# Norms, shift and first projections of a local-attention layer moved into the stage before it and into its own first tiles

## The edit

The norm pieces of the whole batch pair are replaced by pieces of a half batch (`half_out`, `half_in`, `out_stats`, `half_norm`, `half_xn`, `half_rstd`, `half_res`) that exist in the kernel already. The first batch is joined nine to seven parts ahead of the last pass instead of at that pass's part 20; its output norm, residual, input norm, transposes, shift, the projections of tiles 0 and 1, their squares, rotations and norms are placed in the last pass. Tile 0's queries and keys are transposed just before the last pass is turned back. The last two chunks are joined as a pair. The second batch's output norm and input norm are pieces of tiles 0 to 5 of the first layer, with a copy of the transposed output into `xn` so that the bank comes free. Loads move ahead, the memsets shrink to the rows that are read, the whole `hT` memset becomes two columns, `d_sq` gets a buffer of its own, and the arena is laid out anew. GpSimd computes rstd by a power instead of ScalarE's square root.

```diff
+LAST = NPARTS * (SEQS - 1)
 # TensorE
-            def c_join(c):
...
+            def first_batch(c):
+                if c == LAST - 9:
+                    join_turn(0, 0)
+                    join_turn(1, 1)
+                if c == LAST - 7:
+                    join(0, 2)
+                    pe.wait_ge(s_c_neg, SEQS)
+                    join(1, 3)
+                if c == LAST - 4:
+                    for g in range(HALF):
+                        pe.wait_ge(s_c_yc, g + 1)
+                        half_out(2, 0, g, g)
+                if c == LAST + 11:
+                    half_in(3, 0, 0, 2)
+                if c == LAST + 13:
+                    half_in(3, 0, 1, 3)
+                if c == LAST + 16:
+                    pe.wait_ge(s_ld_r, OWN)
+                    proj_qk(0, 0)
+                if c == LAST + 24:
+                    proj_qk(0, 1)
...
-                    if c == NPARTS * (SEQS - 1) + 20:
-                        c_join(0)
-                        c_join(1)
+                    first_batch(c)
             c_weigh(SEQS - 1, QT - 2)
             c_weigh(SEQS - 1, QT - 1)
+            pe.wait_ge(s_c_exp, NPARTS * SEQS)
+            turn_qk(0, 0)
             c_turn_out(SEQS - 1)
-            c_join(2)
-            c_join(3)
-            pe.wait_ge(s_c_yc, NCH)
-            norm_out(2)
-            norm_in(3)
-            pe.wait_ge(s_d_init, 1)
+            join_turn(2, 0)
+            join_turn(3, 1)
+            join(2, 2)
+            join(3, 0)
...
+            def second_out(g):
+                pe.wait_ge(s_c_yc, 3 + g)
+                if g == 0:
+                    pe.wait_ge(s_c_yc, NCH)
+                    proj_qk(0, 2)
+                else:
+                    pe.wait_ge(s_b_yk, g)
+                half_out(2, 1, g, 2)
+            def second_in(g):
+                pe.wait_ge(s_d_oT, 3 + g)
+                half_in(3, 1, g, 2)
...
                 for t in range(14):
-                    step(l, t)
+                    if l == 0 and t < HALF:
+                        step(l, t, lambda: second_out(t), lambda: pe.wait_ge(s_b_yk, t + 1))
+                    elif l == 0 and 4 <= t < 4 + HALF:
+                        step(l, t, lambda: second_in(t - 4), lambda: pe.wait_ge(s_xT, 3 * NCH + t - 1))
+                    else:
+                        step(l, t)
 # VectorE
-            c_divide(SEQS - 2)
-            c_divide(SEQS - 1)
-            norm_out(2)
-            norm_in(3)
-            ch.link(dve.memset(hT[:, :], 0.0))
-            ch.link(dve.memset(d_vs[:, 0, :], 0.0))
-            ch.link(dve.memset(d_kT[:, :, :, :], 0.0))
...
+            def second_batch(t):
+                if t == 0:
+                    kept_stats(0)
+                if t == 1:
+                    kept_stats(1)
+                    kept_norm(0)
+                if t == 2:
+                    kept_norm(1)
+                    in_stats(3, 1, 0)
+                    half_aggr(1, 0)
+                if t == 3:
+                    in_stats(3, 1, 1)
+                    half_aggr(1, 1)
+                    half_xn(3, 1, 0, spread_no("in", 3, 1, 0))
+                if t == 4:
+                    half_xn(3, 1, 1, spread_no("in", 3, 1, 1))
+                    next_hT(2)
+                if t == 5:
+                    next_hT(3)
+            dve.wait_ge(s_c_max, UNITS * SEQS)
...
             tables(0, 0)
+            for g in range(HALF):
+                out_stats(2, 0, g, g)
+                half_aggr(0, g)
+            for g in range(HALF):
+                half_norm(2, 0, g, g, spread_no("out", 2, 0, g))
+            in_stats(3, 0, 0)
+            half_aggr(0, 0)
+            c_divide(SEQS - 2)
+            in_stats(3, 0, 1)
+            half_aggr(0, 1)
+            for g in range(HALF):
+                half_xn(3, 0, g, spread_no("in", 3, 0, g))
+            dve.wait_ge(s_c_turned, LAST)
...
+            next_hT(0)
+            next_hT(1)
             rotate(0, 0)
             add_keys(0, 0)
             norms(0, 0)
+            tables(0, 1)
+            ch.settle()
             rotate(0, 1)
             add_keys(0, 1)
             norms(0, 1)
+            c_divide(SEQS - 1)
+            ch.link(dve.memset(d_vs[WIN:P, 0, :], 0.0))
+            ch.link(dve.memset(d_kT[:, 1, :, :], 0.0))
...
 # ScalarE: in the last pass half_in (two) and square(0, 0), square(0, 1); then
+            turned_qk(0, 0)
+            join_turned(2, 0)
+            join_turned(3, 1)
+            joined(2, 2)
+            joined(3, 0)
...
 # GpSimd
-            norm_out(2)
-            pool.wait_ge(s_d_init, 1)
+            for g in range(HALF):
+                half_rstd("out", 2, 0, g)
+            for g in range(HALF):
+                half_res(2, 0, g)
+            for g in range(HALF):
+                half_rstd("in", 3, 0, g)
...
+                    if l == 0 and t < HALF:
+                        half_rstd("out", 2, 1, t)
+                    if l == 0 and 2 <= t < 2 + HALF:
+                        half_rstd("in", 3, 1, t - 2)
                     step(l, t)
+                    if l == 0 and 1 <= t < 1 + HALF:
+                        half_res(2, 1, t - 1)
```

More of the change, by code:

```diff
@@ L98 @@
 SLOTS = len(DONE) - 1
+LAST = NPARTS * (SEQS - 1)
+OWN = 16 * 9
+FED = 16 * 25
 def ended(c):
@@ L109 @@
            ("out", 1, 0, None), ("in", 2, 0, None), ("out", 1, 1, None), ("in", 2, 1, None)]
+SPREADS += [(kind, k, b, g) for b in range(BATCH) for kind, k in (("out", 2), ("in", 3)) for g in range(HALF)]
 SPREADS += [("ffn", l, b, g) for l in range(DEPTH) for b in range(BATCH) for g in range(HALF)]
@@ L270, in build @@
         mask_b = rel[:, :].bitcast(BF16).rearrange("p (t c) -> p t c", c=P)
-        rot_c, at = carve(0, TILES, 2, HD2)
+        gbuf, at = carve(0, 2, 3, CH)
+        w4down, at = carve(at, DEPTH, 3, P)
+        assert at <= 4 * SEQ
+        rot_c, at = carve(4 * SEQ, TILES, 2, HD2)
         rot_s, at = carve(at, TILES, 2, HD2)
@@ L541, in _ @@
                     sp.wait_ge(s_ld_z, 1)
[L542 to L547, removed]
+                    sp.dma_start(w4qkv[:, :, :], a["L1_ffn_wqkv"].rearrange("l d n -> d l n")).then_inc(s_ld_r, 16)
+                    sp.dma_start(w4o, a["L1_ffn_wo"].rearrange("l (n p) d -> p l n d", p=P)).then_inc(s_ld_r, 16)
+                if s == 2:
+                    sp.dma_start(base_c, a["c_rotc"].rearrange("(t p) n d -> p t n d", p=P)).then_inc(s_ld_r, 16)
+                    sp.dma_start(base_s, a["c_rots"].rearrange("(t p) n d -> p t n d", p=P)).then_inc(s_ld_r, 16)
+                    sp.dma_start(mask_f, a["c_mask"]).then_inc(s_ld_r, 16)
+                    for l in range(DEPTH):
+                        for m, w in enumerate(("L1_ffn_q_scale", "L1_ffn_k_scale")):
+                            sp.dma_start(qk_scale[:, l, m, :], a[w][l].partition_broadcast(P)).then_inc(s_ld_r, 16)
+                if s == 3:
+                    for l in range(DEPTH):
+                        for m, (r, n) in enumerate(M1):
+                            for part in range(2):
+                                sp.dma_start(b4[0:n, l, 3 * part + m:3 * part + m + 1],
+                                             a["L1_ffn_b1"][l, HID * part + r:HID * part + r + n]
+                                             .rearrange("(d o) -> d o", o=1)).then_inc(s_ld_d, 16)
+                        for m, w in enumerate(("L1_ffn_b2", "L1_ffn_ln_g", "L1_ffn_ln_b")):
+                            sp.dma_start(b4[:, l, 6 + m:7 + m], a[w][l].rearrange("(d o) -> d o", o=1))\
+                              .then_inc(s_ld_d, 16)
+            sp.wait_ge(s_c_turned, LAST)
             sp.dma_start(w4up[:, :, :], a["L1_ffn_w1"].rearrange("l d n -> d l n")).then_inc(s_ld_d, 16)
+            sp.wait_ge(s_c_turned, NPARTS * SEQS)
             for l in range(DEPTH):
@@ L551, in _ @@
                     sp.dma_start(w4down[0:n, l, m, :], a["L1_ffn_w2"][l, r:r + n, :]).then_inc(s_ld_d, 16)
[L552 to L559, removed]
             for l in range(DEPTH):
@@ L589, in _ @@
         def _(pe):
[L590 to L604, removed]
             def half_in(k, b, g, bank):
@@ L1092, in c_join, with join @@
                 ins.then_inc(s_c_onT, 1)
+            def join(c, bank):
                 pe.wait_ge(s_c_oT, c + 1)
[L1094 to L1097, removed]
+                pe.matmul(ps[:, bank, :], nat3[:, 3, :], c_oT[c], start=True, stop=True).then_inc(s_c_y, 1)
+            def first_batch(c):
[19 more added lines that the diff above has]
+                    proj_qk(0, 1)
@@ new lines, in proj_qk @@
+            def proj_qk(l, t):
+                    n, par = TILES * l + t, t % 2
+                    pe.wait_ge(s_d_hT, NCH * l + t // 4 + 1)
+                    if exists(t, -1):
+                        pe.wait_ge(s_d_m, n)
+                        pe.wait_ge(s_d_sq, n)
+                    for i in range(2):
```

(161 more changed lines are left out.)

68 lines of the change are left out of this document (20 added, 48 removed).

## The program it belongs to

```python
# x: (2, 1024, 128) float32; every block is x = x + _layernorm(block(_layernorm(x)))
x = x + _layernorm(_L0_attn_ref(_layernorm(x), ...))      # attention, 8 heads
x = x + _layernorm(_L0_ffn_ref(_layernorm(x), ...))       # 8 experts and a shared one
x = x + _layernorm(_L1_attn_ref(_layernorm(x), ...))      # causal alibi attention, 16 heads of 8
x = x + _layernorm(_L1_ffn_ref(_layernorm(x), ...))       # two layers of local attention and gated FFN

def _L1_attn_ref(x, Wq, bq, Wk, bk, Wv, bv, Wo, bo):
    q = (x @ Wq + bq); k = (x @ Wk + bk); v = (x @ Wv + bv)      # to 16 heads
    scores = q k^T / sqrt(8) + alibi;  scores = where(causal, -inf, scores)
    return softmax(scores) v @ Wo + bo

def _layer(x, ...):                          # twice, the second block of L1
    h = shift_token(x)                       # second half of the channels from the token before
    q, k, v = split(h @ wqkv)                # 8 heads of 64
    q = l2norm(q) * qs; k = l2norm(k) * ksc; q, k = rotary_xpos(q, k)
    x = x + local_attention(q, k, v) @ wo    # windows of 64: own and the one before
    h = layernorm(shift_token(x)) * lg + lb
    a, g = split(h @ w1 + b1)
    return x + (a * gelu(g)) @ w2 + b2
```

## The kernel as it stood

| | us |
|---|---|
| median of 3 runs | 1488.88 (1487.14 to 1488.98) |
| the profiled execution's own time | 1488.89 |
| its span, first to last instruction | 1486.8 |
| PE (matmul) busy | 1334.3 (90%) |
| DVE (VectorE) busy | 1028.6 (69%) |
| ACT (ScalarE) busy | 758.3 (51%) |
| POOL (GpSimd) busy | 369.4 (25%) |
| mean granted TensorE clock | 0.951 of full |

### One profiled run, no edit

The page is one execution under the profiler, slowest core; times in us unless marked ns, Lnnn a source line. Parts: engine busy times, 40 slices in busy tenths (PEclk is TensorE's granted clock), DMA queues, the critical chain, the costliest instruction groups (busy, mean ns, idle before and its releaser), DMA issues.

```text
span 1486.8 us, 23948 instructions
## 1 busy us (share of the span) xinstructions
PE 1334.3 (90%) x9009; PEld 792.2 (53%) x9009; DVE 1028.6 (69%) x2202; ACT 758.3 (51%) x1619; POOL 369.4 (25%) x288
## 2 busy tenths in 40 slices
PE   6999999999999999999589999997459998899986
PEld 4767676767767674333223333332227675367652
DVE  5767767687867765775576767660578885888855
ACT  4545444444544442435035666566328885388851
POOL 0000000010000002335420000000138882389832
PEclk9999999999999999999669999999769999999998
DMA  5000000000000000001111311100201110011100
GB/s 143 1 1 0 1 1 1 1 1 1 0 1 1 0 1 0 1 1 61 51 65 51 84 42 39 37 2 2 64 4 37 30 34 12 4 30 38 30 15 28
DMA packets 28685, 34.16 MB, mean 23 GB/s; under 512 B 6594, under 2 KB 21132, under 8 KB 27276
## 3 DMA queue, kind: packets, MB, share of 16 engines
q1 hardware_dynamic: 28572, 32.64, 8.0%
HBM read 20.11 MB, written 4.39 MB: 16 GB/s over the span
## 4 chain that ended last, share of the span: by engine, by line
PE 74%; DVE 13%; ACT 5%; issue 3%; POOL 2%; DMA 2%; SPq 0%; POOLq 0%; DVEq 0%; ACTq 0%
PE ps L697 13%; PE ps L717 8%; PE ps L732 7%; PE ps L1069 5%; PE ps L1148 4%; PE ps L1028 4%; PE ps L1049 3%; DVE negmax L1456 2%; PE ps L1161 2%; PE ps L906 2%; PE ps L1227 2%; PE ps L1200 2%; PE ps L900 2%; PE ps L668 2%; PE ps L1170 2%
## 5 line engine op out<-in xcount | busy, mean ns | idle before, releaser
L2232 ACT ACTIVATE probsT<-ps 128x512 f32<-128x512 f32 (+1 forms) x304 | 163.7, 575 | 106.8 <-PE ps L1053 94.8
L1456 DVE TENSOR_REDUCE negmax<-ps 128x1 f32<-128x1024 f32 x128 | 150.7, 1219 | 72.7 <-PE ps L717 72.6
L2054 ACT ACTIVATE probs<-ps,negmax 128x1024 f32<-128x1024 f32 x128 | 142.7, 1115 | 80.6 <-DVE negmax L1456 76.7
L2060 ACT COPY probsT<-ps 128x512 f32<-128x512 f32 x128 | 74.9, 585 | 168.0 <-PE ps L732 167.9
L2383 POOL TENSOR_SCALAR rstd<-mv 128x4 f32<-128x4 f32 (+1 forms) x23 | 5.4, 233 | 583.6 <-DVE mv L1391 583.4
L732 PEld LDWEIGHTS ps<-ident,probs 128*128 128x128 f32 x1024 | 114.5, 141 | 66.5 <-issue 44.3
L732 PE MATMUL ps<-ident,probs 128*128 128x128 f32 x1024 | 138.2, 277 | 6.6 <-DVE probsT L1469 3.4
L1028 PE MATMUL ps<-arena 76*128 76x512 bf16 (+3 forms) x384 | 113.4, 354 | 26.6 <-DVE cmax L1724 21.1
L717 PE MATMUL ps<-k_st,q_st 64*128 64x512 f32 x512 | 128.9, 622 | 5.9 <-ACT probs L2054 5.9
L1724 DVE CUSTOM_DVE_ANT_0 q_st<-ps,rel 128x256 f32<-128x256 f32 (+7 forms) x128 | 96.7, 755 | 43.3 <-PE ps L1028 42.5
L1724 DVE CUSTOM_DVE_ANT_0 k_st<-ps,rel 128x256 f32<-128x256 f32 (+7 forms) x128 | 96.8, 756 | 42.1 <-PE ps L1028 41.0
(11 more groups left out here) (243 smaller groups left out, 2556.5 us busy)
## 6 DMA issues: line engine op xcount, KB each, us to landing
probsT<-probsT SPq DMA_DIRECT2D x62, 128.0 KB, 2.5
arena<-c_parts SPq DMA_DIRECT2D x32, 192.0 KB
arena<-c_parts SPq DMA_DIRECT2D x16, 128.0 KB
arena<-in_L_ffn_w_dram SPq DMA_DIRECT2D x3, 512.0 KB
c_parts<-probsT SPq DMA_DIRECT2D x2, 768.0 KB, 3.5
arena<-in_c_far_dram SPq DMA_DIRECT2D x16, 96.0 KB
c_parts<-work SPq DMA_DIRECT2D x2, 768.0 KB, 11.2
work<-in_L_ffn_wqkv_dram SPq DMA_DIRECT2D x1, 1536.0 KB
```

Of the source, the lines that this page charges most:

```text
L1456: dve.tensor_reduce(negmax[:, u:u + 1], s2, AX_X, ALU.max, negate=True).then_inc(s_a_negmax, 1)
L2054: act.activation(probs[:, u % NPB, :], s2, ACT.Exp, bias=negmax[:, u:u + 1], accum_out=rowsum[:, u:u + 1]).then_inc(s_a_exp, 1)
L2232: act.activation(c_p[:, kt % 2, j0:j0 + heads, q0 - kt * P:q0 - kt * P + n], ps[:, 4 + c % 2, 0:heads * n].rearrange("p (h n) -> p h n", n ...
```

## Timing with the edit

New time over old: 0.9737, so faster.

| | before | after |
|---|---|---|
| median, us | 1488.01 (1481.57 to 1488.98, 4 runs) | 1447.56 (1446.65 to 1449.87, 4 runs) |
| the profiled execution's span | 1486.8 | 1446.1 |
| PE busy | 1334.3 | 1324.8 |
| DVE busy | 1028.6 | 1028.3 |
| ACT busy | 758.3 | 754.1 |

The ratio is 0.9737, 95% interval 0.9715 to 0.9759: 40 us less, where 25 us (to 1464) had been forecast, with 1454 as the lowest value of the range. No engine's busy time changed by more than 10 us, so the gain is overlap.

What follows compares the result with a forecast made beforehand. The hand-over was taken to be bound by VectorE doing both batches' norms, shift and tables almost alone. 47 us off, less 9 in the last pass, 10 of work and 3 of handshakes, gave 25 us less: 1464 us, range 1454 to 1476.

Steps and rivals of the forecast that it cites:

- the give-backs: Last pass and tiles 0 to 5: losses set against the 47 us gain, 9, 10 and 3 us.
- What is left of the hand-over: After the last turn back: divide and join about 6 us, tile 0 from its scores on 12 us, against 14 before.
- The cost in the last pass: Last attention pass: added TensorE and ScalarE pieces and tile 0's turns, less the first batch's join, cost 8 to 10 us net.
- The cost in the tiles: Tiles 0 to 5: the second batch's norms cost some 10 us, new handshakes an estimated 3 us.
- The handshake term: Inside tiles 0 to 5: new handshakes (copy, statistics, rstd, norm) add an estimated 3 us.
- the work term: Tiles 0 to 5: about 12 us of VectorE work and 4 us of TensorE turns cost some 10 us.
- The TensorE term: Tiles 0 to 5: the second batch's turns add 4 us on TensorE, busy all of 10 us there.
- The way to a slower kernel: Last pass and tiles: fixed queues make TensorE wait for VectorE's and GpSimd's norm chain; 1495 us, chance of slower 0.04.

## Looking back

### Why the forecast missed the range: the direction was right, the give-backs were too large

**The main cause of the gain** is the hand-over from the last turn back of the alibi attention to the first local tile's softmax weights: 66.05 us before, in which VectorE did both batches' norms, masks, shift, tables and rotations nearly alone, and 17.76 us after. With the second batch's norms alone put back between the stages the kernel took 1458.8 us against 1447.6 us, so the second batch's ride in the tiles is worth 11 us and the first batch's move, with the loads, memsets and paired join that go with it, 28 to 29 us; these were not taken apart further.

The forecast was 47 us off the hand-over less 9 us in the last pass, 10 us of work and 3 us of handshakes in the tiles: 25 us. By the stamps of the traces it was 48.3 us off, less 2.3 us in the last two passes and 6.95 us in the tiles, and 1.6 us came off elsewhere: 40.7 us. So 6.7 of the 15.7 us that were missed lie in the passes, 6.0 us in the tiles, 1.3 us in the hand-over and the rest elsewhere.

**What is left of the hand-over: right, with two sizes slightly off.** About 6 us for the divide and join and 12 us for tile 0 from its scores were forecast. Measured from the end of the last turn back, the first took 4.2 us (1049.90 to 1054.11, with the two chunks joined as a pair) and the second 12.66 us (to 1066.77). Of the second, 4.5 us are not tile 0's own: its row maxima were ready at 1058.04 us and its exponentials began at 1062.54 us. Between them the chain goes through the rotation and square of tile 2 and the copy of the second batch's turned output, which stand ahead in the queues.

**The cost in the last pass: the first step that failed.** The pieces placed there were "estimated 8 to 10 us net, for that pass is a ping-pong of both engines"; the pass took 33.38 us against 33.23, and the pass before it, which now holds the join and the output norm's turns, 2.12 us more: 2.3 us in all. The ping-pong was right: cutting the input norm's turns, the projections, copies and squares to a few columns shortened the pass by 3.6 us for 3.9 us of TensorE work taken out, and a second join in it cost 5.6 us at equal clock. The net size was wrong. Those pieces cost 3.6 us and tile 0's eight turns another 1.0 us, and the join that left the pass had held 4.65 us of its chain, so the two cancel. The 0.15 us also has the clock in it: the dips at the start of the pass cost about 1.6 us before (33.23 against 31.61 us in a trace in which the same pass had full clock) and 2.6 us after. Even with this the cost stays far below 8 us.

The forecast gives no price of a single piece, so where its 8 to 10 us came from is not shown; one source of such a size is the price of a turn. A turn is listed with 273 to 277 ns, but eight of them in a row take 0.88 to 1.10 us on the chain, half of the sum or less, because they overlap. By the Trainium skill, Perfetto Trace Analysis, section Identifying the Most-Contended Engine, TensorE's matmul busy share is not a good measure of how close one is to the roofline, because pipelined instructions look smaller in the trace. The overlap stands in this trace, with eight turns of 273 ns each in 1.02 us; but added up, these records come to more than the time and not to less.

**The cost in the tiles: the second step that failed.** 10 us for the work and 3 us for new handshakes were forecast; tiles 0 to 7 stretched by 6.95 us, from 57.80 to 64.75 us. With the pieces cut to a few columns and all handshakes kept, the stretch was 2.55 us, with a clock dip in it; against a trace with the same dip and whole pieces (65.95 against 60.35 us) the work was worth 5.6 us. So the work cost 4.4 to 5.6 us and handshakes and start-up 1.35 to 2.55 us. The handshake term was near; the work term was about twice too large.

It took VectorE's busy share of 8.97 in 10 us for a nearly full engine and let most of some 12 us through. The pieces in tiles 0 to 7 do come to 12.7 us by their rows, the two shifts of 0.83 us among them. But VectorE's busy time there rose by only 9.2 us (50.65 to 59.81), since neighbouring rows overlap by about 0.1 us and since one small operation got shorter: `ss`, 16 columns, is listed with 0.80 us in a steady tile of the kernel before, beside a wide GpSimd operation, and with 0.17 us in tile 2 after. Its seven calls fell from 5.8 to 4.1 us. And idle time took up another 2.2 us (7.15 to 4.94): in a steady tile the chain runs on TensorE. So a part of the busy share was no work, and the share hid room for it. The intervals between the weights of neighbouring tiles show where it was not enough: the weights of tiles 0 and 1 stand 8.60 us apart (8.56 before) with 2.3 us of the moved work between them, those of tiles 4 and 5 8.31 us with 0.8 us, and those of tiles 3 and 4 9.12 us with 2.9 us. Only two intervals grew much: 11.61 us, with 4.3 us of VectorE work (a norm of 3.06 us in it), and 11.34 us, with 2.3 us and a wait of 1.23 us for GpSimd's residual, where the two engines' chains have to meet. The TensorE term, 4 us of turns, was too large as well: four groups of four turns, at 0.44 us each on the chain at full clock.

**The low clock: a small part.** Before, TensorE had half its clock from 1060 to 1100 us, and a pair of projections took 3.77 us instead of 1.77. Keeping the engine busy with idle matmuls through the norms alone changed nothing in the time (ratio 1.0004, 0.9987 to 1.0021); keeping it busy up to the third projection as well took 3.9 us off by the stamps (ratio 0.9963, 0.9950 to 0.9975). So some 4 us of what was won could have been had from the clock alone, without moving any work; the rest needed the overlap. By the Trainium skill, TensorE: Matmul & The Clock Gate, section What's actually happening, the engine is throttled by default and activity lifts it; these traces agree: 0.50 while it mostly waited, 1.00 when it was fed. The dips inside the dense stages, such as 0.90 and 1.00 in the last pass of two kernels whose code is the same up to there, were not explained: in both the chain had run over ScalarE for some 2.1 us just ahead of the pass.

**The way to a slower kernel** that was named, fixed queue places that stall the attention on the norm chain, did not happen: the last pass kept its length to 0.15 us, and the tiles did wait once for GpSimd's residual, by 1.23 us.

### What to carry to other kernels

Where one engine runs a serial stretch between two stages that use all, count its length from the chain, and move it in halves: the part that is ready early into the last pass before, the part that is ready late into the first tiles after. Price each moved piece by a run of such pieces on the chain, not by one record times their number, and net it against what leaves the same pass. Compare two passes only at equal clock: the dip in one of them was worth 2.6 us here, as much as the pieces in question. A tile loop that shows an engine 90% busy may still have room: 12.7 us of added rows cost 6.95 us over seven intervals. Two intervals, which held a norm stretched to 3.06 us and a wait for another engine, gave 6.4 us of that.

### What the runs showed of the hardware that was not expected

VectorE's norm of four tiles in SBUF takes 1.1 us by itself and up to 3 us beside GpSimd's elementwise work. The two calls of it in the changed kernel, from VectorE's timeline:

```profile
1073.87 1.08 DVE L1904 TENSOR_SCALAR xn<-xn,mv,rstd 128x128 f32<-128x128 f32 x4
...
1081.33 3.06 DVE L1904 TENSOR_SCALAR xn<-xn,mv,rstd 128x128 f32<-128x128 f32 x4
```

and what GpSimd did at the second:

```profile
1081.29 1.28 POOL L2585 TENSOR_TENSOR q_st<-probs 128x512 f32<-128x512 f32 x1
1082.52 1.27 POOL L2465 TENSOR_TENSOR x_sb<-x_sb,xn 128x512 f32<-128x512 f32 x1
```

At the first GpSimd had almost only operations of 4 columns. With the second batch put in a row the same pair took 1.11 and 2.05 us, the slower one beside a single residual add of 1.26 us. The added time, 0.9 and 2.0 us, goes with GpSimd's one and two wide operations. It hardly depends on the size of VectorE's operation: with the norm cut to 8 columns it took 0.26 us where GpSimd was idle and 1.31 us when it started together with a GpSimd operation of 1.28 us. By the Trainium skill, GPSIMD Engine Reference, section Key points, GpSimd shares its SBUF interfaces with VectorE and contends with VectorE instructions in a 2-port mode or with two SBUF inputs; the traces agree in that VectorE is held up beside GpSimd. That the port is the cause, and in which mode the norm ran, was not tried by itself. A second batch's norm placed where GpSimd is idle would save an estimated 2 us of VectorE (3.06 less 1.08) in the interval that grew most; no run tried it.
